# Moving the query exponential and half of the state accumulation within a chunk of a fused attention and gated-MLP block

## The chip, the cores and the metric

The kernel runs on one core of one Trainium2 chip. The metric is device time in microseconds (us) from launch to end, the median of several runs; lower is better. Five engines work side by side, each through its own queue in order: TensorE (PE; its weight loads are listed as PEld), VectorE (DVE), ScalarE (ACT), GpSimd (POOL) and SyncE (SP, which only issues transfers). They wait for one another through counting semaphores.

## What is computed

For x of 8 batches x 1024 tokens x 256 channels, layer-normalised to xn:

- linear attention with 16 heads: q, k, v = xn Wq, xn Wk, xn Wv; q and k go through elu(.)+1; kv_state = sum over tokens of k^T v; the output is q kv_state divided by q . (sum of k). To it a three-tap convolution of xn along the tokens is added, and the sum is projected by Wp;
- a gated MLP: (silu(xn Wg) * (xn Wu)) Wd with 768 hidden units;
- out = x + attention part + MLP part.

elu(q)+1 is computed as relu(q) + exp(-relu(-q)). That takes three steps of q here: the "flip" q_neg = relu(-q), the exponential q_exp = exp(-q_neg), and the sum q_sb = q_exp + q_relu.

## The kernel before, in words

The 1024 tokens of a batch are two chunks of 512; step (b, c) works on chunk c of batch b, and there are 16 steps. (0, 0) has a form of its own; (0, 1), (1, 0) and (1, 1) are written out; batches 2 to 6 are a hardware loop that holds (b, 0) and (b, 1); (7, 0) and (7, 1) are written out again. In the text "(3, 1)" is a step of the loop with c = 1. In every step from (1, 0) on, the attention of the same chunk of the batch before (b-1, c) is finished beside the work of (b, c), since its state needs a whole batch.

All matmuls of size are split in high and low f16 halves. The order on TensorE in such a step is written out by hand (line 1280 on):

1. `project_kv(0)`, the queries of the batch before (`query`, line 1094), `project_kv(1)`, `project_q()` into PSUM banks 0 and 1;
2. `accumulate(0)` (line 1150): 32 small f32 matmuls, 128x32 weights and 33 columns, which add k^T v of tiles 0 and 1 to bank 6;
3. `transpose_attn` twice (line 1105): eight f32 transposes;
4. `accumulate(1)`, the same for tiles 2 and 3;
5. `gate_up(0)` to `gate_up(5)` (line 1185), eight matmuls of 512 columns each (here "gate pairs" 0 to 5), with `project_y` of the batch before among them, then `down` twice.

Pairs 0, 2, 4 use banks 2 and 3, pairs 1, 3, 5 banks 0 and 1. So pair 1 waits until q has been read out of banks 0 and 1 (semaphore `q_read`, line 1195), and pair j from 2 on waits until VectorE's `hidden(j-2)` has read the earlier pair (`hid_ready`, line 1197).

ScalarE in a step: the middle tap of the convolution (line 473), `key_parts(0)` and `(1)` (lines 491 to 517), `query_parts` (line 519: the flip at 526 and the exponential at 529), then a load of the Silu table (557), `silu(j)` (536) and `hidden_high(j)` (544) for the six pairs, and at the end of the step a load of the Exp table (582).

VectorE in a step from (1, 0) on: two taps, the statistics of the next chunk, `normalise` twice (line 775), `put_k(0)` (848), two taps (832), `put_k(1)`, `relu_q` (858; it reads banks 0 and 1 after the flip and signals `q_read`), `put_y` twice (806), then `hidden(0)` (896), `put_q` (865), `hidden(1)`, `hidden_low(0)` and so on, and at the end `put_state`, `output`, `put_res`. `relu_q` waits for two semaphores: the flip of its own chunk, and the `put_q` of the chunk before, which reads the tile `q_relu` that it writes. In (0, 1), with no batch before, `put_k(1)` stands ahead of the two taps, and there is neither `query`, `transpose_attn` nor `put_y`.

GpSimd normalises the tokens of the next chunk (line 326, four instructions), issues a transfer that adds x onto the bias (323), and rebuilds xT (361). In (0, 0) it also makes q_sb (line 416).

Of the kernel before, what the change touches and what calls it, by code (L numbers as in the profile page):

```python
# [6 lines left out]
ACT = mybir.ActivationFunctionType  # L7
# [32 lines left out]
def build(nc, x, wqT, wkT, wvT, wpT, bp, conv_w, conv_b, wgT, wuT, wdT, out):  # L40
# [16 lines left out]
    def at(b, c, per_step, k):  # L57

        return b * (CB * per_step) + (c * per_step + k)

    with ExitStack() as ctx:
# [69 lines left out]
        q_neg = sb("q_neg", [P, KT, CHUNK])  # L131
# [20 lines left out]
        ps = ctx.enter_context(nc.psum_tensor("ps", [P, 8, BANK], F32))  # L152
# [9 lines left out]
        FIRST_Q = 4  # L162
# [46 lines left out]
        k_flipped, q_flipped, q_read = sem("k_flipped"), sem("q_flipped"), sem("q_read")  # L209
# [225 lines left out]
        def _(act):  # L435
# [52 lines left out]
            def step(b, c, attend, ahead):  # L488
                past = not (isinstance(b, int) and b == 0 and c == 0)
# [26 lines left out]
                    nc.scalar.activation(k_exp[:, p, :, :], k_neg[:, p, :, :], ACT.Exp,  # L516
                                         scale=-1.0).then_inc(k_parts, 1)

                def query_parts():

                    act.wait_ge(q_done, at(b, c, 1, 1))
                    if past:

                        act.wait_ge(q_ready, at(b, c - 1, 1, 1))
                    bank = 0 if past else FIRST_Q
                    nc.scalar.activation(q_neg[:, :, :], ps[:, bank:bank + 2, :], ACT.Relu,
                                         scale=q_flip).then_inc(q_flipped, 1)
                    act.wait_ge(q_flipped, at(b, c, 1, 1))
                    nc.scalar.activation(q_exp[:, :, :], q_neg[:, :, :], ACT.Exp, scale=-1.0).then_inc(q_parts, 1)

                def silu(j):
# [19 lines left out]
                key_parts(0)  # L551
                key_parts(1)
                if past:
                    query_parts()
                else:
                    high(u_w[0][:, :, :], ffn_raw["u"][:, :].rearrange("p (k n) -> p k n", k=KT), "u", gate_up_hi)
                nc.scalar.preload_act_table(ACT.Silu)
# [23 lines left out]
                if ahead:  # L581
                    nc.scalar.preload_act_table(ACT.Exp)
                    if not past:
                        query_parts()
                        nc.scalar.activation(q_relu[:, :, :], ps[:, FIRST_Q:FIRST_Q + 2, :], ACT.Relu,
                                             scale=q_down).then_inc(q_read, 1)
                else:
                    for ac in range(CB):
                        y_high(b, ac, 0)
                        y_high(b, ac, 1)  # L590
# [5 lines left out]
        def _(dve):  # L596
# [239 lines left out]
            def step(b, c, attend, ahead):  # L836
                past = not (isinstance(b, int) and b == 0 and c == 0)
                nb, ncx = (b, 1) if c == 0 else (b + 1, 0)
                if past:
                    pb, pc = (b, 0) if c == 1 else (b - 1, 1)  # L840

                def put_k(p):

                    dve.wait_ge(k_parts, at(b, c, 2, p + 1))
                    if past:

                        dve.wait_ge(acc_done, at(b, c - 1, 2, p + 1))
                    nc.vector.tensor_tensor(k_sb[:, 2 * p:2 * p + 2, :], k_exp[:, p, :, :], k_relu[:, p, :, :],
                                            ALU.add).then_inc(k_ready, 1)

                def relu_q():

                    dve.wait_ge(q_flipped, at(b, c, 1, 1))
                    if past:

                        dve.wait_ge(q_ready, at(b, c - 1, 1, 1))
                    bank = 0 if past else FIRST_Q
                    nc.vector.tensor_scalar(q_relu[:, :, :], ps[:, bank:bank + 2, :], q_down, 0.0, ALU.mult,
                                            ALU.max).then_inc(q_read, 1)

                def put_q():

                    dve.wait_ge(q_parts, at(b, c, 1, 1))
                    dve.wait_ge(q_read, at(b, c, 1, 1))
                    nc.vector.tensor_tensor(q_sb[:, c, :, :], q_exp[:, :, :], q_relu[:, :, :],
                                            ALU.add).then_inc(q_ready, 1)
# [90 lines left out]
                tap(pb, pc, 1, 2)  # L957
                if attend:
                    put_k(1)
                relu_q()  # L960
                if attend:
                    put_y(b - 1, c, 0, TURNED)
                    put_y(b - 1, c, 1, TURNED)
                if ahead:
                    for j in range(J):
                        hidden(j)
                        if j == 0:
                            put_q()
                        if j >= 1:
                            hidden_low(j - 1)  # L970
                        if attend and j == Y_SPLIT[0]:
                            y_low(b - 1, c, 0)
                        if attend and j == Y_SPLIT[1]:
                            y_low(b - 1, c, 1)
                        if j == (X_SPLIT if attend else FIRST_X_SPLIT):
                            x_low(nb, ncx, 0)
                            x_low(nb, ncx, 1)
                        if j == 4 and not attend:
                            projection_scales()
                    hidden_low(J - 1)  # L980
                    put_state()
                    if attend:
                        output(b - 1, c, 0, WP)
                        output(b - 1, c, 1, WP)
                    if not attend:
                        low(p_w[1][:, :, :], w_raw["p"][:, :, :], "p", p_w[0][:, :, :], p_hi, 1, p_lo)
                    put_res(0, DOWN)
                    put_res(1, DOWN)
                else:
                    hidden(0)  # L990
                    y_low(b - 1, c, 0)
                    hidden(1)
                    hidden_low(0)
                    y_low(b - 1, c, 1)
                    put_state()
                    hidden(2)
                    hidden_low(1)
                    output(b - 1, c, 0, WP)
                    hidden(3)
                    output(b - 1, c, 1, WP)  # L1000
                    hidden_low(2)
                    put_q()
                    hidden(4)
                    hidden_low(3)
                    normalise(b, 0, 0, LAST_QKV[0])
                    hidden(5)
                    normalise(b, 0, 1, LAST_QKV[0])
                    put_y(b, 0, 0, LAST_YT[0])
                    hidden_low(4)
                    put_y(b, 0, 1, LAST_YT[0])  # L1010
                    hidden_low(5)
                    normalise(b, 1, 0, LAST_QKV[1])
                    normalise(b, 1, 1, LAST_QKV[1])
                    put_res(0, LAST_DOWN)
                    output(b, 0, 0, LAST_WP[0])
                    put_y(b, 1, 0, LAST_YT[1])
                    put_y(b, 1, 1, LAST_YT[1])
                    output(b, 0, 1, LAST_WP[0])
                    y_low(b, 1, 0)
                    y_low(b, 1, 1)  # L1020
                    put_res(1, LAST_DOWN)
                    output(b, 1, 0, LAST_WP[1])
                    output(b, 1, 1, LAST_WP[1])
# [5 lines left out]
        def _(pe):  # L1029
# [92 lines left out]
            def step(b, c, attend, ahead):  # L1122
                zero = isinstance(b, int) and b == 0
                past = not (zero and c == 0)
# [25 lines left out]
                def accumulate(p):  # L1150

                    pe.wait_ge(k_ready, at(b, c, 2, p + 1))
                    pe.wait_ge(v_ready, at(b, c, 2, p + 1))
                    if p == 0 and past:

                        pe.wait_ge(acc_kept, at(b, c, 1, 0))
                    if p == 0 and attend:

                        pe.wait_ge(attn_ready, at(b - 1, c, 2, 2))
                    for i in (2 * p, 2 * p + 1):  # L1160
                        for k in range(KT):
                            for g in range(G):
                                rows = slice(g * GROUP, (g + 1) * GROUP)
                                ins = nc.tensor.matmul(ps[rows, STATE, k * VW:(k + 1) * VW],  # L1164
                                                       k_sb[:, i, k * P + g * GROUP:k * P + (g + 1) * GROUP],
                                                       v_sb[:, i, k * G + g, :], start=(i == 0 and k == 0),
                                                       stop=(i == TILES - 1), skip_group_check=True,
                                                       tile_position=(0, g * GROUP))
                    ins.then_inc(acc_done, 1)
# [120 lines left out]
                if attend:  # L1290
                    transpose_attn(b - 1, c, 0, TURNED)
                    transpose_attn(b - 1, c, 1, TURNED)
                accumulate(1)
                gate_up(0)
                gate_up(1)
                if isinstance(b, int) and b == 1 and c == 0:

                    pe.wait_ge(p_hi, 1)
                    pe.wait_ge(p_lo, 1)
# [76 lines left out]
```

## Time and profile before

| | |
|---|---|
| time, median of 3 runs | 507.38 us (507.33 to 507.74) |
| the profiled execution: time, span | 506.9 us, 505.3 us |
| granted TensorE clock | 0.999 |
| busy: PE, DVE, ACT, POOL | 491.4, 430.5, 334.3, 144.7 us |

The span is from the first instruction's start to the last one's end; the difference to the profiled execution's own time, 1.6 us, lies around it. In a timeline, several instructions of one kind in a row are merged: the first number is the start in us from the span's start, the second the length of the merged piece, and in square brackets stands how long the engine had been idle just before and what ended that. Matmuls overlap at their ends, so the length of a merged piece of matmuls reaches past the start of the next one.

### The profile page before, as it was taken

To read this page: it belongs to the slowest core of one execution; us is meant where nothing else is said; L and a number is where in the kernel's file an instruction comes from. 1 tells how busy PE (TensorE), PEld (TensorE's weight loads), DVE (VectorE), ACT (ScalarE), POOL (GpSimd) and SP (SyncE) were. 2 spreads that over 40 slices of the span, in tenths; PEclk is the share of its full clock that TensorE was granted. 3 is DMA by queue.
4 is the path that set the end of the run, shared out by engine and by line. 5 is a ranking of instruction groups with operands and counts; after the bars stand their busy time and mean duration, and the time that the engine had idled before them with its cause. 6 is when DMAs were issued, how large, how long until landed. Compare 5 with 4: busy or idle time off the path is not lost.

```text
span 505.3 us, 11017 instructions
## 1 busy us (share of the span) xinstructions
PE 491.4 (97%) x3968; PEld 306.1 (61%) x3968; DVE 430.5 (85%) x833; ACT 334.3 (66%) x522; POOL 144.7 (29%) x152
## 2 busy tenths in 40 slices
PE   7888999999999999999999999999999999999997
PEld 6545364755747566474756657475565756657576
DVE  4889898889888898988889888889888889897786
ACT  2676866667485775757667485667758576674770
POOL 3563415140321405033140502314041141401050
PEclk9999999999999999999999999999999999999999
DMA  8573434333524423252352325233342442233012
GB/s 307 183 91 77 86 82 87 68 111 51 151 43 111 99 45 125 41 166 42 83 125 42 125 42 164 43 82 100 54 138 42 126 82 42 87 50 74 3 42 84
DMA packets 68653, 45.36 MB, mean 90 GB/s; under 512 B 33424, under 2 KB 68112, under 8 KB 68624
## 3 DMA queue, kind: packets, MB, share of 16 engines
q1 hardware_dynamic: 59360, 35.79, 25.2%
q0 software_dynamic: 8448, 8.39, 11.0%
q10 hardware_dynamic: 816, 0.79, 0.5%
q8 instruction: 19, 0.31, 0.3%
q14 instruction: 10, 0.08, 0.0%
HBM read 20.32 MB, written 8.39 MB: 57 GB/s over the span
## 4 chain that ended last, share of the span: by engine, by line
PE 88%; DVE 5%; ACT 3%; DMA 2%; issue 1%; ACTq 0%; DVEq 0%
PE ps L1202 16%; PE ps L1039 16%; PE ps L1211 15%; PE ps L1221 15%; PE ps L1145 15%; PE ps L1101 5%; PE ps L1110 3%; PE ps L1164 2%; DMA wv_raw<-in_L_attn_Wv_dram 2%; DVE maxima L665 1%; DVE hl L902 1%; DVE hid L896 1%; ACT hh L544 1%; DVE cb L764 0%; PE ps L1085 0%
## 5 line engine op out<-in xcount | busy, mean ns | idle before, releaser
L536 ACT ACTIVATE act_g<-ps,scales 128x512 f32<-128x512 f32 x96 | 65.9, 687 | 42.0 <-PE ps L1211 39.7
L896 DVE SCALAR_TENSOR_TENSOR hid<-act_g,scales,ps 128x512 f32<-128x512 f32 x96 | 71.4, 744 | 21.2 <-ACT act_g L536 20.7
L902 DVE TENSOR_TENSOR hl<-hid,hh 128x512 f16<-128x512 f32 x96 | 66.3, 691 | 1.8 <-ACT hh L544 0.4
L361 POOL TENSOR_TENSOR xT<-xh,xl 128x1024 f32<-128x1024 f16 x15 | 32.3, 2153 | 109.4 <-issue 109.4
L544 ACT ACTIVATE hh<-hid 128x512 f16<-128x512 f32 x96 | 59.7, 622 | 5.3 <-DVE hid L896 5.3
L1202 PE MATMUL ps<-xh,g_wh 128*128 128x512 f16 x192 | 57.6, 382 | 2.1 <-ACT u_wh L455 1.4
L1211 PE MATMUL ps<-xl,g_wh 128*128 128x512 f16 x192 | 57.1, 379 | 0.0
L1202 PE MATMUL ps<-xh,u_wh 128*128 128x512 f16 x192 | 57.1, 379 | 0.0
L1211 PE MATMUL ps<-xl,u_wh 128*128 128x512 f16 x192 | 57.1, 379 | 0.0
L1221 PE MATMUL ps<-d_wh,hh 128*128 128x256 f16 x384 | 52.4, 273 | 2.2 <-DVE hid L896 2.2
L499 ACT ACTIVATE k_neg<-ps,scales 128x512 f32<-128x512 f32 x30 | 20.6, 687 | 49.4 <-PE ps L1145 49.4
L1221 PE MATMUL ps<-d_wh,hl 128*128 128x256 f16 x384 | 52.7, 273 | 0.1
L326 POOL TENSOR_SCALAR xn<-x_in,neg_mean,rstd 128x256 f32<-128x256 f32 x62 | 51.5, 843 | 4.3 <-POOL rstd L333 4.2
L473 ACT ACTIVATE local<-xT,cb,cw 128x512 f32<-128x512 f32 x32 | 24.3, 807 | 42.3 <-POOL xT L361 39.3
L832 DVE SCALAR_TENSOR_TENSOR local<-xT,cw,local 128x512 f32<-128x512 f32 x60 | 45.2, 790 | 0.4 <-ACT local L473 0.4
L1221 PEld LDWEIGHTS ps<-d_wh,hh 128*128 128x128 f16 x384 | 37.3, 98 | 7.5 <-ACT hh L544 2.2
L1221 PEld LDWEIGHTS ps<-d_wh,hl 128*128 128x128 f16 x384 | 37.3, 98 | 5.1 <-DVE hl L902 0.7
L912 DVE SCALAR_TENSOR_TENSOR res<-ps,scales,xb 128x512 f32<-128x512 f32 x32 | 23.7, 746 | 17.3 <-PE ps L1221 17.3
L357 POOL TENSOR_TENSOR xT<-xh,xl 128x2 f32<-128x2 f16 x8 | 1.8, 224 | 122.2 <-DMA xl<-xn_l 85.8
L333 POOL TENSOR_TENSOR rstd<-var_eps,half 128x4 f32<-128x4 f32 x15 | 15.9, 1057 | 72.6 <-DVE var_eps L622 72.6
L1101 PEld LDWEIGHTS ps<-state,q_sb 128*128 128x128 f32 x256 | 32.1, 190 | 2.9 <-DVE hid L896 0.6
L1101 PE MATMUL ps<-state,q_sb 128*128 128x136 f32 x256 | 32.5, 279 | 0.3 <-DVE hid L896 0.3
(149 smaller groups left out, 965.5 us busy)
## 6 DMA issues: line engine op xcount, KB each, us to landing
xb<-bp_sb SPq DMA_DIRECT2D x16, 512.0 KB, 3.4
xb<-in_L_attn_x_dram POOLq DMA_DIRECT2D x16, 512.0 KB, 5.9
x_in<-in_L_attn_x_dram SPq DMA_DIRECT2D x15, 512.0 KB, 4.1
out_dram<-out_sb SPq DMA_DIRECT2D x14, 512.0 KB, 2.9
out_dram<-out_sb SPq DMA_DIRECT2D x4, 256.0 KB, 2.1
wg_int<-in_L_ffn_w_gate_dram SPq DMA_DIRECT2D x1, 768.0 KB, 7.1
wu_int<-in_L_ffn_w_up_dram SPq DMA_DIRECT2D x1, 768.0 KB, 8.6
wd_int<-in_L_ffn_w_down_dram SPq DMA_DIRECT2D x1, 768.0 KB, 11.1
```

The costliest lines, as they stand in the source:

```text
L326: return nc.gpsimd.tensor_scalar(xn[:, i, :], x_in[:, c, i, :], neg_mean[:, c, i:i + 1], rstd[:, c, i:i + 1], ALU.add, ALU.mult)
L536: nc.scalar.activation(act_g[:, j % 2, :], ps[:, gate_bank(j), :], ACT.Silu, scale=silu_in).then_inc(silu_ready, 1)
L544: nc.scalar.activation(hh[:, j, :], hid[:, j % 2, :], ACT.Copy).then_inc(hh_ready, 1)
L832: nc.vector.scalar_tensor_tensor(out=here, in0=xT[:, c, k, side:side + CHUNK], scalar=cw[:, k, side:side + 1], in1=here, op0=ALU.mult, op1 ...
L896: nc.vector.scalar_tensor_tensor(out=hid[:, j % 2, :], in0=act_g[:, j % 2, :], scalar=h_mul, in1=ps[:, gate_bank(j) + 1, :], op0=ALU.mult, ...
L902: nc.vector.tensor_tensor(hl[:, j, :], hid[:, j % 2, :], hh[:, j, :], ALU.subtract).then_inc(hl_ready, 1)
L1039: ins = nc.tensor.matmul(dst, stat(s, k), mov(m, k), start=(n == 0 and k == 0), stop=(n == len(TERMS) - 1 and k == KT - 1))
L1101: ins = nc.tensor.matmul(ps[:, banks[p] + i % 2, k * AW:(k + 1) * AW], q_sb[:, c, k, i * P:(i + 1) * P], state[:, k, :], start=True, stop= ...
L1145: ins = nc.tensor.matmul(ps[:, 2 * p + i, :], x2[s][:, c, 2 * p + i, k, :], kv_w[m][:, k, :], start=(n == 0 and k == 0), stop=(n == len(TE ...
L1202: nc.tensor.matmul(dst, w[0][:, k, cols], xh[:, c, :, k, :], start=(k == 0), stop=False)
L1211: ins = nc.tensor.matmul(tiles_of(gate_bank(j) + n), w[0][:, k, j * P:(j + 1) * P], xl[:, c, :, k, :], start=False, stop=(k == KT - 1))
L1221: ins = nc.tensor.matmul(ps[:, banks[p], i * D:(i + 1) * D], h[:, j, t], w[:, j, :], start=start and i == 0, stop=stop, skip_group_check=True)
```

## The change

The flip stays where it was, but the exponential of q goes to the end of the step, behind the load of the Exp table (in the last step, which has no such load, it stays behind the flip). The wait for `put_q` of the chunk before goes with it. `put_q` of a chunk moves on VectorE from behind `hidden(0)` of its own step into the next step, between `put_k(1)` and `relu_q`; the last step does so for the chunk before it and does its own `put_q` where it did. On TensorE `accumulate(1)` moves from ahead of gate pair 0 to behind gate pair 1. Step (0, 0) keeps its order.

```diff
-                def query_parts():
+                def query_flip():
                     act.wait_ge(q_done, at(b, c, 1, 1))
-                    if past:
-
-                        act.wait_ge(q_ready, at(b, c - 1, 1, 1))
                     bank = 0 if past else FIRST_Q
                     nc.scalar.activation(q_neg[:, :, :], ps[:, bank:bank + 2, :], ACT.Relu,
                                          scale=q_flip).then_inc(q_flipped, 1)
+
+                def query_exp():
+
                     act.wait_ge(q_flipped, at(b, c, 1, 1))
+                    if past:
+
+                        act.wait_ge(q_ready, at(b, c - 1, 1, 1))
                     nc.scalar.activation(q_exp[:, :, :], q_neg[:, :, :], ACT.Exp, scale=-1.0).then_inc(q_parts, 1)
...
                 if past:
-                    query_parts()
+                    query_flip()
+                    if not ahead:
+                        query_exp()
...
                 if ahead:
                     nc.scalar.preload_act_table(ACT.Exp)
                     if not past:
-                        query_parts()
+                        query_flip()
+                    query_exp()
+                    if not past:
...
-                def put_q():
+                def put_q(b, c):
...
                 if attend:
                     put_k(1)
+                    put_q(pb, pc)
                 relu_q()
...
                         hidden(j)
-                        if j == 0:
-                            put_q()
...
-                    put_q()
+                    put_q(b, c)
                     hidden(4)
...
-                accumulate(1)
                 gate_up(0)
                 gate_up(1)
+                accumulate(1)
```

## Rows read from the trace of the kernel before

**Rows 1.** Chain that ended last: first projections of (1, 0), (3, 0), (3, 1), (4, 0).

```profile
71.53 2.59 PE ps L1145 x12
...
191.03 2.59 PE ps L1145 x12
...
221.02 2.59 PE ps L1145 x12
...
250.85 2.59 PE ps L1145 x12
```

**Rows 2.** Timeline, PE, step (3, 1): last of project_q to gate pair 4.

```profile
230.05 0.59 PE L1039 MATMUL ps<-xl,q_wh 128*128 128x512 f16 x2
230.57 0.46 PE L1164 MATMUL ps<-v_sb,k_sb 128*32 128x33 f32 x32
230.96 1.09 PE L1110 MATMUL ps<-ident,attn 128*128 128x128 f32 x8
231.99 0.46 PE L1164 MATMUL ps<-v_sb,k_sb 128*32 128x33 f32 x32
232.38 0.61 PE L1202 MATMUL ps<-xh,g_wh 128*128 128x512 f16 x2
...
235.84 0.60 PE L1202 MATMUL ps<-xh,g_wh 128*128 128x512 f16 x2
...
239.38 0.59 PE L1202 MATMUL ps<-xh,g_wh 128*128 128x512 f16 x2
```

**Rows 3.** Timeline, PE and PEld, step (3, 0): transposes, gate pair 4, weight load of pair 2.

```profile
200.97 1.09 PE L1110 MATMUL ps<-ident,attn 128*128 128x128 f32 x8
...
209.54 0.59 PE L1202 MATMUL ps<-xh,g_wh 128*128 128x512 f16 x2
...
206.01 0.11 PEld L1202 LDWEIGHTS ps<-xh,g_wh 128*128 128x128 f16 x2 [0.49 <-DVE hid L896]
```

**Rows 4.** Timeline, ACT, step (3, 1): exponential, first silu, and the next step's tap.

```profile
231.83 1.06 ACT L529 ACTIVATE q_exp<-q_neg 128x1024 f32<-128x1024 f32 x1
...
234.32 0.69 ACT L536 ACTIVATE act_g<-ps,scales 128x512 f32<-128x512 f32 x1
...
250.52 1.52 ACT L473 ACTIVATE local<-xT,cb,cw 128x512 f32<-128x512 f32 x2 [2.75 <-POOL xT L361]
```

**Rows 5.** Timeline, DVE, step (3, 1): put_k(1), relu_q, hidden(0), put_q.

```profile
230.45 0.69 DVE L848 TENSOR_TENSOR k_sb<-k_exp,k_relu 128x512 f32<-128x512 f32 x1
231.83 1.28 DVE L858 TENSOR_SCALAR q_relu<-ps,scales 128x1024 f32<-128x1024 f32 x1 [0.69 <-ACT q_neg L526]
...
235.04 0.75 DVE L896 SCALAR_TENSOR_TENSOR hid<-act_g,scales,ps 128x512 f32<-128x512 f32 x1 [0.60 <-ACT act_g L536]
235.70 1.22 DVE L865 TENSOR_TENSOR q_sb<-q_exp,q_relu 128x1024 f32<-128x1024 f32 x1
```

**Rows 6.** Timeline, DVE, step (3, 1): two instructions of which the second waits for the first.

```profile
226.96 0.35 DVE L784 RECIPROCAL rden<-den 128x32 f32<-128x32 f32 x1
...
227.42 0.69 DVE L789 TENSOR_TENSOR attn<-ps,rden 128x512 f32<-128x512 f32 x1
```

**Rows 7.** Timeline, PE, step (0, 1): gate pairs 1 and 2.

```profile
56.05 0.60 PE L1202 MATMUL ps<-xh,g_wh 128*128 128x512 f16 x2 [0.45 <-DVE q_relu L858]
...
57.84 0.60 PE L1202 MATMUL ps<-xh,g_wh 128*128 128x512 f16 x2
```

**Rows 8.** Timeline: POOL's normalising in (3, 1) and (1, 0); DVE's put_k(0) in (3, 0).

```profile
226.95 3.63 POOL L326 TENSOR_SCALAR xn<-x_in,neg_mean,rstd 128x256 f32<-128x256 f32 x4 [0.30 <-POOL rstd L333]
...
77.98 4.08 POOL L326 TENSOR_SCALAR xn<-x_in,neg_mean,rstd 128x256 f32<-128x256 f32 x4 [0.24 <-POOL rstd L333]
...
198.07 0.98 DVE L848 TENSOR_TENSOR k_sb<-k_exp,k_relu 128x512 f32<-128x512 f32 x1
```

**Rows 9.** Timeline, PE, step (7, 1): transposes and gate pair 2.

```profile
470.09 1.09 PE L1110 MATMUL ps<-ident,attn 128*128 128x128 f32 x8
...
474.97 0.60 PE L1202 MATMUL ps<-xh,g_wh 128*128 128x512 f16 x2
```

## The prediction

> **What bounds the kernel now.** I read the chain of waits first. From (1, 0) to the end of (7, 0) it runs on TensorE almost without a break; its projections come back every 29.83 us ((3, 1), from 221.02 to 250.85) or 29.99 us ((3, 0), from 191.03 to 221.02) [rows 1]. So only what shortens TensorE's own row of matmuls, or its few gaps, can count. The timeline of one step shows those gaps. Twelve projections take 2.59 us, 0.216 each [rows 1], yet the merged pair at 230.05 is 0.59 long [rows 2]: a merged row reaches 0.16 past the moment at which the next could begin. The transposes are thus through at 230.96 + 1.09 - 0.16 = 231.89. I call this the mark and count from it. In (3, 1) accumulate(1) starts at +0.10, pair 0 at +0.49, pair 2 at +3.95, pair 4 at +7.49; a pair takes (235.84 - 232.38) / 2 = 1.73 [rows 2]. Two pairs from +3.95 would give +7.41, so 0.08 is lost before pair 4. In (3, 0) the mark is 201.90 and pair 4 comes at +7.64, 0.15 later than in (3, 1): there the weights of pair 2 wait 0.49 us of weight-load idle time for hidden(0) [rows 3]. Behind pair 4 both kinds of step run alike. What can be won is small: 0.08 in a common step, 0.23 in the five (b, 0) steps of the loop.
>
> **The exponential.** It leaves 1.06 us ahead of the table load. That buys nothing by itself: silu(0) at 234.32 follows the end of pair 0 (232.38 + 1.73 = 234.11) by 0.21 [rows 2, 4], so the matmuls were its last wait as well. At the end of the step it falls into the 2.75 us in which ScalarE sits idle ahead of the next tap [rows 4]: 1.06 fits, cost nothing. If that cover were gone, the tap and then key_parts would be late by at most 1.06.
>
> **accumulate(1).** It costs 0.49 where it stands (pair 0 at +0.49). Behind pair 1 it follows f16 matmuls, as accumulate(0) does: 230.05 + 0.43 = 230.48, and it starts at 230.57, 0.09 late, then takes 0.39 until the transposes [rows 2]. That is 0.48, so no gain in the sum, but pairs 0 and 1 come 0.49 earlier: silu(0) and silu(1) with them, and hidden(1) is early enough for pair 3. Pair 1 could start at +1.73.
>
> **put_q, the step that decides.** VectorE now has 0.69 idle ahead of relu_q, and put_q takes 1.22 [rows 5]. put_k(1) ends at 231.14; a following instruction starts some 0.09 before the end (put_q at 235.70 behind hidden(0), which ends at 235.79), so put_q runs from 231.06 to 232.28. relu_q may not overlap it: it now waits for put_q's own signal, the second of its two semaphores. The nearest row for such a pair with two semaphores is the reciprocal that ends at 227.31 and its user at 227.42: 0.11 [rows 6]. I take 0.11; the lower bound is the overlap of -0.08 seen without such a wait. Then relu_q runs from 232.39 to 233.67 (1.28 [rows 5]). TensorE wakes 0.05 later (hidden(0) ends at 235.79, pair 2 starts at 235.84 [rows 2, 5]): pair 1 at 233.72, +1.83 instead of +1.73. So 0.10 is waited where nothing was. Queued behind relu_q are put_y and hidden(0). put_y took from 233.11 to 234.44 (hidden(0)'s start less its 0.60 idle [rows 5]), so hidden(0) starts near 235.00 and ends at 235.75, +3.86, still ahead of pair 2.
>
> Pair 2 follows at 1.83 + 1.73 + 0.49 = +4.05, pair 4 at +7.52 with a hundredth for a late weight load. hidden(2), which pair 4 waits for, follows pair 2 as closely as now, so nothing is won there.
>
> A rule speaks to the 0.11. The Trainium skill, VectorE: DVE Perf Modes, section "The DRAIN you can't avoid", says that successive VectorE instructions wait for the pipe to empty anyway and that a semaphore between them costs nothing extra. By it relu_q would follow put_q at the common distance. The rows do not agree: 0.09 of overlap without a wait, 0.11 of gap with one.
>
> **The sum**, step by step:
> - the seven steps like (3, 1), which are (1, 1), (7, 0) and (2, 1) to (6, 1): 7.52 - 7.49 = +0.03 each, +0.21;
> - the five (b, 0) steps of the loop: 7.52 - 7.64 = -0.12 each, -0.60;
> - (0, 1): pair 1 waits for relu_q now as before, which nothing moves, and starts at 56.05 [rows 7]. accumulate(1) used to be hidden in that wait and no longer is: pair 2 at 56.05 + 1.73 + 0.49 = 58.27 instead of 57.84, +0.43. What follows there runs through ScalarE and VectorE in a row without slack, so I keep it whole;
> - (7, 1): pair 2 at +4.05 instead of +3.95 [rows 9], +0.10;
> - (1, 0): +0.03, and a stretch of put_q. There POOL's normalising ends at 82.06, 10.53 after the step's start, while put_q's place is 10.04 after it; in (3, 1) POOL ends at 230.58, 9.56 after the start [rows 1, 8]. That VectorE and POOL hold each other up is in the row of put_k(0), 0.98 beside POOL's normalising against 0.69 without [rows 5, 8]. Bounds: 0 and 0.49; I take 0.40, nearer the end that the overlap gives.
>
> 0.21 - 0.60 + 0.43 + 0.10 + 0.43 = +0.57. The profiled execution took 506.9, with 505.3 of span; the sum gives it 507.5. The median of the runs stands 0.48 above that execution, so 507.38 + 0.57 = 508.0 (rounded). A measurement of this kernel can tell about 0.2%, 1.0 us: "no change" is 506.4 to 508.4. For this forecast alone the single terms' bounds give 507.2 to 508.7.
>
> **Rivals.**
> *Pair 1 does not wait.* If relu_q follows put_q without the gap, it starts near 232.20 and ends at 233.48, and pair 1 keeps +1.73 (233.62). Pair 4 then comes at 4 x 1.73 + 0.49 = +7.41: seven steps -0.08, five -0.23, (0, 1) +0.43, (7, 1) nothing, (1, 0) +0.32. Sum -0.96, 506.4; without the stretch in (1, 0) 506.0. For it: most VectorE rows overlap. Against it: rows 6. By the Trainium skill's section on the DRAIN, cited above, this is what would happen.
>
> *put_q is stretched in every step (slower).* Place: between put_k(1) and relu_q. If POOL's work reaches into it everywhere, as it does into put_k(0), put_q grows by 0.98 - 0.69 = 0.29, and 0.29 more in the 12 steps where I put none is 3.5 us: 511.5. It decides from 0.04 per step on (0.04 x 12 passes 508.4). Against it: the normalising of (3, 1) is over 0.48 before put_q starts, and put_k(1) at 230.45, which still overlaps its end, took 0.69 [rows 5, 8]. The Trainium skill, SBUF — State Buffer, section "Who interferes with whom", says that a VectorE instruction with two SBUF inputs contends with a GpSimd one that reads SBUF. The 0.98 agrees, and put_q has two such inputs; by it (1, 0) alone is hit.
>
> *The loop's late hidden(0) stays.* I have not seen why hidden(0) is late in (b, 0) alone. If the 0.15 returns behind the later put_y, five steps lose 0.15 of their gain: +0.75, 508.7. Against it: hidden(0) has 4.05 - 3.86 = 0.19 of room.
>
> **How the numbers follow.** The forecast gets 0.66, of which 0.52 falls within 0.2%, 0.12 above and 0.02 below. Pair 1 unwaited gets 0.18, split 0.11 faster and 0.07 no change, since it lies on the edge. The stretch everywhere gets 0.06, the late hidden(0) 0.10, both slower. Together: faster 0.13, same 0.59, slower 0.28. The range runs from 506.3 to 509.0; it leaves out the stretch everywhere and the better half of the first rival.
>
> **What would show it.** In the trace after: pair 0 right behind the transposes; relu_q near +0.50 with put_q ahead of it, and a gap of 0.11 between them; pair 1 waiting for q_relu, at +1.83; pair 4 at +7.52 in (3, 0) and (3, 1) alike, so steps of one length; (0, 1) longer by 0.43; put_q of about 1.6 in (1, 0) and 1.22 elsewhere. A pair 1 at +1.73, or steps of (b, 1) shorter than 29.83, would prove me wrong towards faster; a put_q above 1.26 in the loop, or an idle ScalarE no longer there ahead of the tap, towards slower.

## The result, and the profile after

| | before | after |
|---|---|---|
| median of 22 runs each | 507.49 us (506.82 to 508.49) | 508.07 us (507.63 to 509.43) |
| ratio after / before, 95% interval | | 1.0017 [1.001, 1.0023] |
| the profiled execution: time, span | 506.9, 505.3 us | 508.79, 507.2 us |

The forecast was 508.0 us, "no change within 0.2%". The ratio, set on the 507.49 of before, is +0.86 us, with 0.5 to 1.2 as its interval; the two medians by themselves differ by 0.58. The sum had said +0.57. So the changed kernel is slower by about as little as was forecast. Two terms of the sum were nevertheless wrong, in opposite directions, and the experiments showed something that the prediction had not seen: half of the change is a gain.

The profiled span is 1.9 us longer, 507.2 against 505.3, twice what the ratio says. Some 0.6 of it lies in (0, 0), whose code is the same in both: the first projection of (0, 1) comes at 44.10 instead of 43.47. Another 0.5 is VectorE late out of that opening (below, step (0, 1)). Neither comes from the change, so a single span is a poor measure here. The lengths of the steps, from first projection to first projection, are a sharper one: among the loop's steps of one kind they agree to 0.02 us. All lengths below are such differences of start times on TensorE (projections, or transposes, which keep their place in a step).

TensorE in (3, 1), which answers to [rows 2]; the bracket in a PEld row is weight-load idle time and what ended it:

```profile
232.09 0.46 PE L1170 MATMUL ps<-v_sb,k_sb 128*32 128x33 f32 x32
232.48 1.09 PE L1116 MATMUL ps<-ident,attn 128*128 128x128 f32 x8
233.41 0.59 PE L1208 MATMUL ps<-xh,g_wh 128*128 128x512 f16 x2
...
235.25 0.60 PE L1208 MATMUL ps<-xh,g_wh 128*128 128x512 f16 x2
...
237.08 0.46 PE L1170 MATMUL ps<-v_sb,k_sb 128*32 128x33 f32 x32
237.47 0.60 PE L1208 MATMUL ps<-xh,g_wh 128*128 128x512 f16 x2
...
240.94 0.60 PE L1208 MATMUL ps<-xh,g_wh 128*128 128x512 f16 x2
...
235.24 0.11 PEld L1208 LDWEIGHTS ps<-xh,g_wh 128*128 128x128 f16 x2 [0.44 <-DVE q_relu L865]
```

The mark is 232.48 + 1.09 - 0.16 = 233.41, and pair 0 starts on it: `accumulate(1)` is gone from there. From the mark, pair 1 is at +1.84 (forecast +1.83), pair 2 at +4.06 (+4.05), pair 4 at +7.53 (+7.52). Pair 1, which waited for nothing before, now waits for `q_relu` (the bracket).

VectorE and ScalarE around it, which answer to [rows 4, 5]:

```profile
231.97 0.69 DVE L855 TENSOR_TENSOR k_sb<-k_exp,k_relu 128x512 f32<-128x512 f32 x1
232.58 1.22 DVE L872 TENSOR_TENSOR q_sb<-q_exp,q_relu 128x1024 f32<-128x1024 f32 x1
233.91 1.28 DVE L865 TENSOR_SCALAR q_relu<-ps,scales 128x1024 f32<-128x1024 f32 x1
...
249.35 1.06 ACT L532 ACTIVATE q_exp<-q_neg 128x1024 f32<-128x1024 f32 x1
...
252.06 1.52 ACT L473 ACTIVATE local<-xT,cb,cw 128x512 f32<-128x512 f32 x2 [1.65 <-POOL xT L361]
```

`put_q` ends at 232.58 + 1.22 = 233.80 and `relu_q` starts at 233.91: the gap of 0.11 that was taken from [rows 6]. `relu_q` ends at 235.19 and pair 1 follows at 235.25. The exponential lies in ScalarE's idle time, of which 1.65 is left of 2.75; it costs nothing, as forecast.

First projections in the chain that ended last, against [rows 1]:

```profile
192.66 2.59 PE ps L1151 x12
...
222.54 2.59 PE ps L1151 x12
```

(3, 0) lasts 222.54 - 192.66 = 29.88 instead of 29.99. In the timeline the transposes of (3, 1) and (4, 0) stand at 232.48 and 262.37, 29.89 apart, where (3, 1) had 29.83. The two kinds of step now have one length, as forecast.

The step (1, 0), against [rows 8]:

```profile
79.50 5.13 POOL L326 TENSOR_SCALAR xn<-x_in,neg_mean,rstd 128x256 f32<-128x256 f32 x4 [0.24 <-POOL rstd L333]
...
82.56 0.68 DVE L855 TENSOR_TENSOR k_sb<-k_exp,k_relu 128x512 f32<-128x512 f32 x1
83.16 1.21 DVE L872 TENSOR_TENSOR q_sb<-q_exp,q_relu 128x1024 f32<-128x1024 f32 x1
```

`put_k(1)` and `put_q` have their usual 0.68 and 1.21. It is POOL that was held: its four normalising instructions took 5.13 instead of 4.08, and the end of them, 84.63, falls just behind the end of `put_q`, 84.37. The step, 29.90, is no longer than the others: nothing waited for POOL.

The step (7, 1), against [rows 9]:

```profile
471.26 1.12 ACT L523 ACTIVATE q_neg<-ps,scales 128x1024 f32<-128x1024 f32 x1 [0.26 <-PE ps L1045]
472.96 1.06 ACT L532 ACTIVATE q_exp<-q_neg 128x1024 f32<-128x1024 f32 x1 [0.58 <-DVE q_sb L872]
474.04 1.28 ACT L562 ACT_TABLE_LOAD   x1
475.33 0.69 ACT L539 ACTIVATE act_g<-ps,scales 128x512 f32<-128x512 f32 x1
...
471.55 1.09 PE L1116 MATMUL ps<-ident,attn 128*128 128x128 f32 x8
...
476.85 0.60 PE L1208 MATMUL ps<-xh,g_wh 128*128 128x512 f16 x2 [0.25 <-DVE hid L903]
```

Here the exponential stayed behind the flip, but now it sits idle for 0.58 us until `put_q` of (7, 0) has read `q_exp`. The table load and silu(0) follow it in a row, silu(0) at +2.85 from the mark (472.48), hidden(0) after that, and pair 2 starts at +4.37 where the forecast had +4.05 and before had +3.95.

The step (0, 1), against [rows 7]:

```profile
57.17 0.61 PE L1208 MATMUL ps<-xh,g_wh 128*128 128x512 f16 x2 [1.08 <-DVE q_relu L865]
...
59.40 0.60 PE L1208 MATMUL ps<-xh,g_wh 128*128 128x512 f16 x2
```

Pair 1 waits 1.08 for `relu_q`, where `accumulate(1)` used to stand in that wait and 0.45 was left; pair 2 comes 2.23 after pair 1 instead of 1.79.

The step lasts 28.84, and 28.19 to 28.28 in the four kernels below that have the same order on TensorE there. The excess lies ahead of `relu_q`. These are VectorE and POOL at the start of the step, first before, then after:

```profile
42.41 2.34 POOL L416 TENSOR_TENSOR q_sb<-q_exp,q_relu 128x1024 f32<-128x1024 f32 x1 [1.95 <-ACT q_relu L585]
42.91 1.86 DVE L764 TENSOR_SCALAR cb<-cb_raw,scales 128x2 f32<-128x2 f32 x1
```

```profile
42.69 2.34 POOL L416 TENSOR_TENSOR q_sb<-q_exp,q_relu 128x1024 f32<-128x1024 f32 x1 [2.59 <-ACT q_relu L592]
42.77 2.27 DVE L765 SCALAR_TENSOR_TENSOR scales<-power,scales 128x1 f32<-128x1 f32 x1
```

In both, a tiny VectorE instruction lasts until POOL has made q_sb (44.77 and 44.75, 45.04 and 45.03). In the other nine profiles it is the one that makes `cb`; in this profile VectorE was held four instructions earlier in the same chain, and those four still had to follow. The scales of the convolution are then written 1.95 after the first projection instead of 1.46 (46.05 - 44.10, 44.93 - 43.47). That 0.5 is scatter of the opening and not the change: e3 below, whose code up to there is the same, has 28.21.

### The profile page after: what moved, and what is told of

The parts are those of the page before. It is cut to its first block, busy times and chain, and to the rows that moved or that the text cites. A ratio compares the mean times of both kernels' runs of the same rounds, so it can differ in the third digit from the quotient of the medians.

```text
span 507.2 us, 11022 instructions
## 1 busy us (share of the span) xinstructions
PE 492.1 (97%) x3968; PEld 306.3 (60%) x3968; DVE 431.5 (85%) x833; ACT 334.1 (66%) x522; POOL 145.6 (29%) x152
## 4 chain that ended last, share of the span: by engine, by line
PE 86%; DVE 6%; ACT 4%; issue 2%; DMA 2%; ACTq 0%; DVEq 0%
PE ps L1208 16%; PE ps L1151 15%; PE ps L1045 15%; PE ps L1217 15%; PE ps L1227 15%; PE ps L1107 5%; PE ps L1116 3%; PE ps L1170 2%; DMA wv_raw<-in_L_attn_Wv_dram 2%; DVE hl L909 1%; DVE maxima L672 1%; DVE hid L903 1%; ACT hh L547 1%; ACT act_g L539 0%; DVE scales L765 0%
## 5 line engine op out<-in xcount | busy, mean ns | idle before, releaser
L909 DVE TENSOR_TENSOR hl<-hid,hh 128x512 f16<-128x512 f32 x96 | 68.3, 711 | 1.8 <-ACT hh L547 0.4
L326 POOL TENSOR_SCALAR xn<-x_in,neg_mean,rstd 128x256 f32<-128x256 f32 x62 | 52.6, 860 | 4.3 <-POOL rstd L333 4.2
```

The source lines that it names most:

```text
L326: return nc.gpsimd.tensor_scalar(xn[:, i, :], x_in[:, c, i, :], neg_mean[:, c, i:i + 1], rstd[:, c, i:i + 1], ALU.add, ALU.mult)
L909: nc.vector.tensor_tensor(hl[:, j, :], hid[:, j % 2, :], hh[:, j, :], ALU.subtract).then_inc(hl_ready, 1)
```

## The experiments

The theory: the change is two moves that meet in one place. `accumulate(1)` behind pair 1 brings pairs 0 and 1 forward by 0.49; `put_q` ahead of `relu_q` holds `relu_q`, and so pair 1, back by 0.10, through the 0.11 between two VectorE instructions of which the second waits for the first. The rivals are that `put_q`'s time itself delays something, that the exponential's place matters, or that the moves are worth something only together. The first four kernels ran on one chip with 29 runs of before (median 507.27), the other four on another with 20 (median 507.41); so kernels are compared below by their ratios to before.

**e1: the whole change, with `accumulate(1)` back in its old place.**

```diff
+                accumulate(1)
                 gate_up(0)
                 gate_up(1)
-                accumulate(1)
```

> The change with accumulate(1) back ahead of gate pair 0; the exponential and put_q stay moved. Counted from the end of the transposes. My theory (in the changed kernel pair 1 waits 0.10 for relu_q because pair 0 starts 0.49 earlier; put_q between relu_q and that wait is harmless as soon as pair 1 is wanted at +2.22 only): pair 1 at +2.22 unwaited, pair 2 at +3.95 to +4.11, hidden(1) no longer behind put_q, so pair 4 at +7.42 to +7.45 in (3, 1) instead of +7.52, steps (b, 1) of 29.77 to 29.80 us instead of 29.88; (0, 1) 0.4 shorter than in the changed kernel; (7, 1) unchanged, 45.7. In all 0.8 to 1.6 us under the changed kernel, ratio to the kernel before 0.998 to 1.0. Rival (the moved accumulation is what brings the loop's gain, the moved put_q only costs): pair 4 back at +7.64 in (3, 0) and +7.49 or later in (3, 1), steps of 29.99 and 29.83 or longer, time within 0.4 us of the changed kernel.

Measured: 507.65 (506.6 to 508.34, 11 runs), ratio 1.0003 [0.9994, 1.0012]. Transposes of (3, 0), (3, 1) and (4, 0):

```profile
201.85 1.09 PE L1116 MATMUL ps<-ident,attn 128*128 128x128 f32 x8
...
231.79 1.09 PE L1116 MATMUL ps<-ident,attn 128*128 128x128 f32 x8
...
261.57 1.09 PE L1116 MATMUL ps<-ident,attn 128*128 128x128 f32 x8
```

29.94 and 29.78, each 0.05 under before. Pair 1 waits for nothing, since `relu_q` has the 0.49 of `accumulate(1)` to finish in: in the loop `put_q`'s new place costs nothing by itself, and it gains a little. Before, pair 3 waited for `hidden(1)`, which stood behind `put_q`:

```profile
236.84 0.74 DVE L896 SCALAR_TENSOR_TENSOR hid<-act_g,scales,ps 128x512 f32<-128x512 f32 x1
...
237.64 0.60 PE L1202 MATMUL ps<-xh,g_wh 128*128 128x512 f16 x2
```

`hidden(1)` ended at 237.58 and pair 3 followed at 237.64, where pair 2 would have let it start at 235.84 + 1.73 = 237.57: this is, to a hundredth, the 0.08 that a common step lost. In e1 it is gone. So the theory holds for the (b, 1) steps. The whole time fell by less than the 0.8 to 1.6 that I expected (0.7 by the ratios), as (3, 0) stayed near its 29.99, nearly what the rival had said; (7, 1) kept its 45.74, as expected.

**e2: the kernel before, with `accumulate(1)` alone moved behind pair 1.**

```diff
-                accumulate(1)
                 gate_up(0)
                 gate_up(1)
+                accumulate(1)
```

> The kernel before with accumulate(1) behind gate pair 1 and nothing else moved. My theory (the moves only work together: silu(0) is held by the table load behind the exponential, hidden(1) by put_q): pair 0 at 0.00, pair 1 at +1.73 unwaited (relu_q ends at +1.22), silu(0) still at +2.42 behind the table load, pair 2 at +3.95 in (3, 1) and +4.11 in (3, 0), pair 4 at +7.49 and +7.64, steps of 29.83 and 29.99 as in the kernel before; (0, 1) 0.43 longer. In all +0.4 us, ratio 1.0005 to 1.0013. Rival (the place of the accumulation alone makes the steps even): steps of about 29.88 or less in (3, 0), ratio under 1.000.

Measured: **505.88** (505.69 to 506.2, 7 runs), ratio **0.9971 [0.996, 0.9982]**. That expectation fell. The timeline of (3, 0) to (4, 0):

```profile
200.87 1.09 PE L1110 MATMUL ps<-ident,attn 128*128 128x128 f32 x8
...
230.67 1.09 PE L1110 MATMUL ps<-ident,attn 128*128 128x128 f32 x8
...
231.60 0.59 PE L1202 MATMUL ps<-xh,g_wh 128*128 128x512 f16 x2
...
233.33 0.59 PE L1202 MATMUL ps<-xh,g_wh 128*128 128x512 f16 x2
...
237.28 0.59 PE L1202 MATMUL ps<-xh,g_wh 128*128 128x512 f16 x2
...
239.00 0.60 PE L1202 MATMUL ps<-xh,g_wh 128*128 128x512 f16 x2
...
260.43 1.09 PE L1110 MATMUL ps<-ident,attn 128*128 128x128 f32 x8
...
232.61 1.28 ACT L557 ACT_TABLE_LOAD   x1
233.91 0.69 ACT L536 ACTIVATE act_g<-ps,scales 128x512 f32<-128x512 f32 x1
...
236.43 0.74 DVE L896 SCALAR_TENSOR_TENSOR hid<-act_g,scales,ps 128x512 f32<-128x512 f32 x1
```

The steps are 29.80 and 29.76. With the exponential still ahead of the table load, silu(0) follows that load (232.61 + 1.28 = 233.89) and no longer the end of pair 0: +2.31 from the mark instead of +2.43. I had expected the exponential's place to take the gain back. But 0.12 is enough, for hidden(1) ends at 237.17, 0.11 ahead of pair 3, and pairs 1, 3 and 4 stand at +1.73, +5.68 and +7.40. The 0.08 that a common step used to lose, and the 0.23 of a (b, 0) step but for 0.04, are won by this one move.

**e3: the whole change, but in (7, 1) `put_q` of (7, 0) ahead of `put_k(1)`, where VectorE sits idle for 1.3 us.**

```diff
+                if attend and not ahead:
+                    put_q(pb, pc)
                 if attend:
                     put_k(1)
+                if attend and ahead:
                     put_q(pb, pc)
```

> The change, but in the last step (7, 1) put_q of the chunk before runs ahead of put_k(1), where VectorE is idle 1.3 us. My theory ((7, 1) is longer by 0.43 because its exponential now waits for put_q, and with it the table load and silu(0)): the exponential follows the flip at once, silu(0) at +2.42 instead of +2.86, pair 1 at +1.73, pair 2 at +3.95 instead of +4.38, step (7, 1) 45.2 to 45.4 instead of 45.74; all other steps as in the changed kernel; 0.3 to 0.5 us under the changed kernel, ratio to before 1.0003 to 1.0015. Rival (the loss in (7, 1) comes from elsewhere, such as a longer end): step (7, 1) stays near 45.7 though silu(0) is at +2.42.

Measured: 507.44 (507.2 to 508.35, 11 runs), ratio 1.0006 [0.9997, 1.0015]. The timeline of (7, 1):

```profile
470.20 1.12 ACT L523 ACTIVATE q_neg<-ps,scales 128x1024 f32<-128x1024 f32 x1 [0.26 <-PE ps L1048]
471.35 1.06 ACT L532 ACTIVATE q_exp<-q_neg 128x1024 f32<-128x1024 f32 x1
...
468.59 1.22 DVE L872 TENSOR_TENSOR q_sb<-q_exp,q_relu 128x1024 f32<-128x1024 f32 x1
```

The exponential follows the flip at once, since `put_q` is over at 469.81. The last step is back at 45.31 from 45.74, and the steps of the loop are as after. This edit takes away two waits, the exponential's and the 0.10 of pair 1; e4 below takes away the second alone and leaves the step at 45.74. So the 0.43 of (7, 1) was the exponential's wait.

**e4: the whole change, with two buffers for `q_relu`, so that `relu_q` has nothing of `put_q` to wait for.**

```diff
-        q_relu = sb("q_relu", [P, KT, CHUNK])
+        q_relu = sb("q_relu", [P, CB, KT, CHUNK])
...
-                    if past:
-
-                        dve.wait_ge(q_ready, at(b, c - 1, 1, 1))
-                    nc.vector.tensor_scalar(q_relu[:, :, :], ps[:, bank:bank + 2, :], q_down, 0.0, ALU.mult,
+                    nc.vector.tensor_scalar(q_relu[:, c, :, :], ps[:, bank:bank + 2, :], q_down, 0.0, ALU.mult,
...
```

(The other lines that name `q_relu` get the index of the buffer.)

> The change with two q_relu tiles, used in turn, so that relu_q need not wait for put_q; all else as changed. My theory (0.11 between put_q and relu_q is the wait for put_q's signal, and pair 1's wait hangs on it): relu_q starts 0.08 to 0.09 before put_q ends, at +0.30, ends at +1.59, pair 1 at +1.73 without a wait, pair 4 at +7.42 to +7.44 instead of +7.52, steps of 29.78 to 29.80 instead of 29.88, (7, 1) unchanged (45.7, held by silu(0)); 1.0 to 1.4 us under the changed kernel, ratio to before 0.998 to 1.000. Rival (successive VectorE instructions are parted by the same gap with or without a signal, as a section of the Trainium skill's page VectorE: DVE Perf Modes would have it): relu_q still at +0.50, pair 1 at +1.83, steps of 29.88, time as the changed kernel's.

Measured: 506.31 (506.07 to 507.08, 11 runs), ratio 0.9984 [0.9975, 0.9993], by the ratios 1.7 us under after. The timeline of (3, 1):

```profile
231.72 1.22 DVE L869 TENSOR_TENSOR q_sb<-q_exp,q_relu 128x1024 f32<-128x1024 f32 x1
232.85 1.28 DVE L862 TENSOR_SCALAR q_relu<-ps,scales 128x1024 f32<-128x1024 f32 x1
...
231.62 1.09 PE L1113 MATMUL ps<-ident,attn 128*128 128x128 f32 x8
...
234.28 0.59 PE L1205 MATMUL ps<-xh,g_wh 128*128 128x512 f16 x2
```

`put_q` ends at 232.94 and `relu_q` starts 0.09 before that, where it started 0.11 behind it with the wait: the wait is worth 0.20 us. Pair 1 is back at +1.73 (mark 232.55), and every step of the loop lasts 29.76, a little less than the 29.78 to 29.80 that I expected; hence the larger gain. The rule weighed in the prediction (the Trainium skill, VectorE: DVE Perf Modes, "The DRAIN you can't avoid": measured on a chain of copies, a semaphore between VectorE instructions costs nothing extra) does not hold for this pair: the two kernels differ there in the wait and in the buffer that `relu_q` writes.

**e5: the whole change, with `accumulate(1)` in its old place in (0, 1) alone.**

```diff
+                if not attend:
+                    accumulate(1)
                 gate_up(0)
                 gate_up(1)
-                accumulate(1)
+                if attend:
+                    accumulate(1)
```

> The change, but in the one step (0, 1) accumulate(1) stays ahead of gate pair 0. My theory (there it used to lie in the time in which pair 1 waits for relu_q, and behind pair 1 it is paid in full): (0, 1) is 0.35 to 0.45 shorter than where the accumulation stands behind pair 1 (28.2 to 28.3 in the profiles so far whose early part was undisturbed), so 27.7 to 27.9; all other steps as in the changed kernel (29.88, last one 45.74); 0.3 to 0.5 us under the changed kernel. Rival (the wait for relu_q moves along, or ScalarE and VectorE behind it take up the difference): (0, 1) at 28.2 or more.

Measured: 507.6 (507.26 to 509.04, 11 runs), ratio 1.0008 [0.9998, 1.0017]. The timeline of (0, 1):

```profile
57.04 0.60 PE L1208 MATMUL ps<-xh,g_wh 128*128 128x512 f16 x2 [0.45 <-DVE q_relu L865]
...
58.78 0.59 PE L1208 MATMUL ps<-xh,g_wh 128*128 128x512 f16 x2
```

The wait of pair 1 is 0.45 again and pair 2 follows 1.74 later. (0, 1) lasts 27.87. In all ten profiles of this study it lasts 27.67 to 27.90 with `accumulate(1)` ahead of pair 0, and 28.19 to 28.28 with it behind pair 1, save the 28.84 of after: the move costs 0.3 to 0.6 there, 0.46 between the means (27.78 and 28.24, without after).

**e6: the whole change, but `put_q` at the end of its own step, between the two `put_res`, instead of ahead of the next `relu_q`.**

```diff
                     put_k(1)
-                    put_q(pb, pc)
...
+                put_q(b, c)
```

(The added line stands between `put_res(0, DOWN)` and `put_res(1, DOWN)`.)

> The change, but put_q runs at the end of its own step, between the two put_res, where VectorE was idle for 1.0 to 1.6 us. My theory (the moved accumulation gives all of the gain, put_q ahead of relu_q takes it back, and in (7, 1) delays the exponential): relu_q at -0.06 again, pair 1 at +1.73, pair 4 at +7.40 in all steps, steps of 29.76 for c = 0 and c = 1 alike, (7, 1) at 45.31; 1.9 to 2.2 us under the changed kernel, ratio to before 0.996 to 0.998. Rival (put_q at the step's end is late, with the second put_res, the taps and normalise behind it, and the projections of the next step wait for res_ready): a new wait at project_kv(1) or at the queries, steps of 29.85 or more.

Measured: 506.43 (505.75 to 507.48, 9 runs), ratio 0.9981 [0.9971, 0.9991], just short of the 0.996 to 0.998 that I expected. The loop's steps last 29.76 and (7, 1) 45.32, but (1, 0) 30.01. The timeline, in the loop and around the start of (1, 0):

```profile
219.33 2.57 DVE L872 TENSOR_TENSOR q_sb<-q_exp,q_relu 128x1024 f32<-128x1024 f32 x1
...
72.55 1.21 DVE L872 TENSOR_TENSOR q_sb<-q_exp,q_relu 128x1024 f32<-128x1024 f32 x1
73.69 0.74 DVE L919 SCALAR_TENSOR_TENSOR res<-ps,scales,xb 128x512 f32<-128x512 f32 x1
...
74.48 2.12 PE L1107 MATMUL ps<-state,q_sb 128*128 128x136 f32 x16
```

In the loop `put_q` takes 2.57 there, beside POOL's rebuilding of xT (line 361, 2.12 us from 218.70), and costs nothing: no one waits. In (1, 0) the first queries of the kernel wait for the second `put_res`, which stands behind `put_q` (73.69 + 0.74 = 74.43, queries at 74.48); that step is 0.16 longer than before.

**e7 and e8: e6 and e2, each with `accumulate(1)` in its old place in (0, 1).** In e8 `put_q` and the exponential stand where they stood before the change.

```diff
+                if not attend:
+                    accumulate(1)
                 gate_up(0)
                 gate_up(1)
+                if attend:
+                    accumulate(1)
```

(The one `accumulate(1)` of either kernel goes.)

> The version of the run before with accumulate(1) left ahead of gate pair 0 in (0, 1). Both effects should add: steps of 29.76, (0, 1) 27.7 to 27.9, (7, 1) 45.31; 0.35 us under the run before, 2.2 to 2.6 us under the changed kernel, ratio to before about 0.9965. Rival: what (0, 1) gains is given back in (1, 0), whose length then grows by the same 0.35.

> The kernel before with accumulate(1) behind pair 1 in all steps but (0, 1), the exponential and put_q untouched. My theory (that move alone makes the gain; leaving (0, 1) as it was saves its cost): steps of 29.76 (c = 1) and 29.80 (c = 0 of the loop), (0, 1) 27.9, (7, 1) 45.31; 0.35 us under the run with the accumulation moved everywhere, ratio to before 0.996 to 0.9975, and 0.2 us above the version with put_q at the step's end. Rival: as fast as that version or faster, so that moving the exponential and put_q is worth nothing even at a good place.

Measured: e7 506.17 (505.39 to 506.43, 6 runs), ratio 0.997 [0.9958, 0.9982]; e8 **505.48** (505.21 to 506.36, 5 runs), ratio **0.9961 [0.9947, 0.9974]**. In e8 the transposes of (3, 0), (3, 1) and (4, 0) start at 201.53, 231.33 and 261.09, so the steps are 29.80 and 29.76, as in e2; in e7 both are 29.76. So moving the exponential and `put_q`, at a place where it disturbs the loop nowhere, wins 0.04 in five steps, 0.2 in all, and loses 0.27 in (1, 0) (30.03 in e7, 29.76 in e8). Which of the two moves wins the 0.04 no run separates. I had expected e8 to come out 0.2 above e7; the intervals overlap and settle no order between the two. e8 is simpler, has the lowest median of all, and its whole interval lies below both kernels of the case.

## Why the prediction was right, and where it was not

| step, us | before | after | forecast change | e1 | e2 | e4 | e6 | e8 |
|---|---|---|---|---|---|---|---|---|
| (0, 1) | 27.90 | 28.84 | +0.43 | 27.67 | 28.28 | 28.28 | 28.19 | 27.71 |
| (1, 0) | 29.85 | 29.90 | +0.43 | 29.85 | 29.76 | 29.76 | 30.01 | 29.76 |
| five (b, 0) of the loop | 29.99 | 29.88 | -0.12 | 29.94 | 29.80 | 29.76 | 29.76 | 29.80 |
| seven like (3, 1) | 29.83 | 29.89 | +0.03 | 29.78 | 29.76 | 29.76 | 29.76 | 29.76 |
| (7, 1) to the end | 45.31 | 45.74 | +0.10 | 45.74 | 45.31 | 45.74 | 45.32 | 45.31 |

Summed over the steps, the lengths give e2 -1.15, e4 -0.9, e6 -1.2 and e8 -1.7 us against before; the ratios give -1.5, -0.8, -1.0 and -2.0. These agree within the ratios' intervals. For after the lengths give +1.3 and for e1 -0.4, both outside the intervals (0.5 to 1.2, -0.3 to 0.6); with the scatter of the one step (0, 1) taken out, that is with +0.46 and 0 for it, they give +0.8 and -0.2, inside. So the steps account for the times, as far as one profile of each kernel can tell.

- **What bounds the kernel** was right: TensorE's own row, and 0.08 or 0.23 to win per step. e4 wins just that, 0.07 and 0.23.
- **The exponential at no cost** was right in the loop, and that it buys nothing in a common step was right too: in e4 it is out of silu(0)'s way, in e2 it is not, and a common step lasts 29.76 in both.
- **put_q and the 0.11** was right to a hundredth (e4), as were the places of pairs 1, 2 and 4. The rival "pair 1 does not wait" is what e4 builds: its +7.41 for pair 4 was measured as +7.40.
- **The seven common steps**: the places came out as forecast, yet the steps grew by 0.05 to 0.06 and not 0.03, about 0.2 over seven. Pair 4 accounts for 0.04 (+7.53 against +7.49); the last hundredth or two I did not trace.
- **(1, 0), the stretch of put_q**, failed: forecast 0.40, measured none. The step read the contention in one direction only, as VectorE held up by POOL. The rows show POOL held instead, 5.13 for 4.08; so it is in the five kernels with `put_q` in that place (5.13 or 5.14), and in none of the five without it (4.08 to 4.11). The trace of before had shown it in this very step, where `put_k(1)` ran in the midst of POOL's normalising (77.98 to 82.06):

```profile
81.03 0.68 DVE L848 TENSOR_TENSOR k_sb<-k_exp,k_relu 128x512 f32<-128x512 f32 x1
```

In (3, 0), (3, 1) and (1, 0) of before the normalising takes 3.10, 3.63 and 4.08, and `put_k(0)` beside it 0.98, 0.73 and 0.68: the longer the one, the shorter the other. The prediction took the first of the three for the rule, and the 0.69 that it set against it was not free of POOL either. The Trainium skill, SBUF — State Buffer, section "Who interferes with whom", has it that the shared port is an exclusive lock and that whoever issues first blocks the other. That one side alone loses, 1.05 on POOL's side with 0.68 and 1.21 unchanged on VectorE's, agrees with that. Who came first the rows leave open: POOL's last normalising instruction starts at 82.08, ahead of `put_k(1)` and `put_q`, but beside VectorE's two taps (81.08 to 82.63), and it ends at 84.63, behind `put_q`.

- **(7, 1), the sum of +0.10**, failed: measured +0.43. The part on the exponential dealt with the steps in which it moves away, and forgot the one in which it stays and inherits the wait for `put_q` of the step before. ScalarE's chain in that step (flip, exponential, table load, silu(0)) had no room for it. e3 takes back all of the 0.43; e4, which frees pair 1 and leaves the exponential's wait, takes back none of it.
- **(0, 1)** was right in size and cause (e5): +0.43 forecast, 0.46 between the means.
- **The rivals.** `put_q` is 1.22 in the loop, so it is not stretched in every step. Pair 4 stands at +7.52 in (3, 0) and at +7.53 in (3, 1), so the late `hidden(0)` of the loop did not stay; why it was late before remains open. The bounds "507.2 to 508.7" were given without their sum.

The two misses, -0.38 in (1, 0) and +0.33 in (7, 1), nearly cancel, and the 0.2 of the common steps lies within what the times can tell. The mechanism of the loop was right; that the total came out was partly luck.

What the change gives away is now plain. The move of `accumulate(1)` would have won 0.07 to 0.19 per step by itself (e2, against 0.3 to 0.6 lost once in (0, 1)), but it also takes away the 0.49 us in which `relu_q` could be late, while `put_q` ahead of `relu_q` makes it late. Either move alone shortens a common step (29.76, 29.78); together they make it longer (29.89), through one wait of 0.10 at pair 1.

## What to carry to other kernels

When a change holds two moves, work out each alone, and then ask whether one uses up the slack that the other needs: here the slack was 0.49 us of small matmuls ahead of a wait. Where an instruction takes over an older wait, go through every step that runs it, the last and the first too, and not only the loop. On steps of equal work, lengths read to 0.02 us from one profile say more than times that scatter by 1 us.

## What the runs showed of the hardware that was not expected

- `relu_q`'s wait for `put_q`, the VectorE instruction ahead of it, cost 0.20 us of start time (start 0.09 before the other's end without it, 0.11 after it with it: e4 against after). Without it the thirteen steps from (1, 0) to (7, 0) are 1.65 us shorter together.
- VectorE and POOL held each other up in both directions, and far. A `put_q` that otherwise takes 1.22 took 2.57 beside POOL's xT (e6): it started 0.63 behind POOL's instruction and ended 1.08 after its end (221.90, 220.82). In after a VectorE instruction on 128x1 took 2.27 beside POOL's q_sb. And POOL's normalising grew by 1.05 beside two VectorE instructions in a row, which were not slowed at all.
- The opening scatters though its code is the same. The 36 warm-up matmuls at the start (line 1053) had a median of 275 ns in the profile of e6 and of 421 ns in that of e7, and the transposes behind them began at 8.66 and 9.80, though the granted clock reads 1.00 (the higher level, 2.4 GHz) throughout in both. I did not find the cause. Over the ten profiles the first projection of (0, 1) lay between 43.40 and 44.74, about as wide as the scatter of the single times (506.8 to 508.5 for before).
